# A two-layer graph network on one core: indirect DMAs without a bound, wider pieces in the first product, eight dense units of ten in the middle stage

**Trace summary.** One profiled execution on the slowest core, in us unless ns is written; L12 is line 12 of the kernel. 1 busy time (PEld: TensorE's weight loads), 2 busy tenths in 40 slices (PEclk: granted clock), 3 DMA queues, 4 the chain that ended last, 5 costly groups with the idle time before them and its releaser, 6 DMA issues.

```text
span 4088.8 us, 33658 instructions
## 1 busy us (share of the span) xinstructions
PE 2314.8 (57%) x10718; PEld 1677.4 (41%) x10718; DVE 1740.0 (43%) x3340; ACT 848.0 (21%) x1616; POOL 2036.9 (50%) x2011
## 2 busy tenths in 40 slices
PE   1465666664654555555464667516766666748662
PEld 1344444443443444444353445414555344414341
DVE  3355555567232222223222323203346576866661
ACT  0121221211221212122121222202333112302121
POOL 7535344542445353534445433566555445735566
PEclk9677777876666666657566667756777777758775
DMA  2111111111001010101001000111111100100000
GB/s 50 39 53 53 52 50 55 54 38 51 22 22 27 21 28 21 28 22 27 23 24 26 25 25 23 24 19 21 30 31 33 23 11 18 32 9 27 23 24 9
DMA packets 116559, 121.96 MB, mean 30 GB/s; under 512 B 51152, under 2 KB 82035, under 8 KB 116410
## 3 DMA queue, kind: packets, MB, share of 16 engines
q1 hardware_dynamic: 52413, 91.70, 6.9%
q0 software_dynamic: 64000, 28.40, 4.5%
HBM read 60.15 MB, written 64.31 MB: 30 GB/s over the span
## 4 chain that ended last, share of the span: by engine, by line
PE 31%; another core or an unknown queue 28%; issue 17%; DVE 15%; ACT 6%; SPq 1%; POOL 1%; DVEq 0%; ACTq 0%; DMA 0%; POOLq 0%
PE V L573 7%; PE V L606 5%; PE C L584 4%; PE C L548 4%; PE T L533 4%; DVE var L1294 2%; PE V L802 2%; ACT sq L967 2%; ACT xT L959 1%; DVE region L1325 1%; PE C L580 1%; DVE region L1616 1%; POOL out_rows L516 1%; PE C L544 1%
## 5 line engine op out<-in xcount | busy, mean ns | idle before, releaser
L465 POOL DMA_INDIRECT ring<-in_x,index x800 | 802.6, 1003 | 592.0 <-DMA index<-in_src 280.3
L489 POOL DMA_INDIRECT x_table<-region,index_out x400 | 396.3, 991 | 826.1 <-DVE index_out L1515 711.8
L1294 DVE TENSOR_REDUCE var<-sq 125x16 f32<-125x512 f32 x325 | 221.8, 683 | 1187.8 <-ACT sq L967 659.4
L516 POOL DMA_INDIRECT out_rows<-region,scatter_to x400 | 422.3, 1056 | 343.3 <-DVE region L1463 222.0
L465 POOL DMA_INDIRECT ring<-x_table,index x400 | 412.7, 1032 | 281.6 <-issue 121.8
L967 ACT ACTIVATE sq<-C 125x512 f32<-125x512 f32 x300 | 178.8, 596 | 1472.4 <-remote 862.9
L548 PE MATMUL C<-center,xT 128*125 128x128 f32 x1400 | 246.7, 333 | 412.9 <-issue 202.0
L573 PE MATMUL V<-xT,w_q 128*128 128x500 f32 x600 | 382.5, 776 | 127.5 <-ACT xT L959 120.7
L548 PEld LDWEIGHTS C<-center,xT 128*125 128x125 f32 x1400 | 224.5, 238 | 449.9 <-issue 385.0
L584 PE MATMUL C<-w_c,hid 128*125 128x32 f32 x2400 | 364.0, 313 | 70.2 <-issue 69.2
L606 PE MATMUL V<-region,hT 128*125 128x288 f32 x800 | 279.9, 481 | 207.7 <-DVE region L1387 105.3
(11 more groups left out here) (257 smaller groups left out, 3126.5 us busy)
## 6 DMA issues: line engine op xcount, KB each, us to landing
ring<-in_x,index POOLq DMA_INDIRECT x800
nodes<-in_x SPq DMA_DIRECT2D x25, 500.0 KB
x_table<-nodes SPq DMA_DIRECT2D x25, 500.0 KB
x_plain<-nodes SPq DMA_DIRECT2D x25, 500.0 KB
nodes<-x_plain SPq DMA_DIRECT2D x50, 250.0 KB
out_rows<-nodes SPq DMA_DIRECT2D x50, 250.0 KB
x_table<-region,index_out POOLq DMA_INDIRECT x400
ring<-x_table,index POOLq DMA_INDIRECT x400
```

What stands on the lines that cost most here:

```text
L465: pool.indirect_dma_start(out=ring[0:ROWS, j, s * F:(s + 1) * F], out_offset=None, in_=table, in_offset=bass.IndirectOffsetOnAxis(ap=index ...
L489: pool.indirect_dma_start(out=x1_table[:, :], out_offset=bass.IndirectOffsetOnAxis(ap=index_out[0:ROWS, j, s:s + 1], axis=0), in_=rows_out ...
L516: pool.indirect_dma_start(out=out[:, :], out_offset=bass.IndirectOffsetOnAxis(ap=scatter_to[0:ROWS, e:e + 1], axis=0), in_=diff[0:ROWS, e ...
L1294: v.tensor_reduce(unit(var, k), slots(squares(k)), AX.X, ALU.add).then_inc(var_ready, 1)
```

**Timings so far.**

| what | value |
|---|---|
| time, median of 3 | 4118.72 us (4101.39 to 4133.99) |
| the profiled execution | 4090.57 us, span 4088.8 us |
| granted TensorE clock, mean | 0.705 |
| PE busy | 2314.8 us (57%), 10718 matmuls |
| DVE busy | 1740.0 us (43%) |
| ACT busy | 848.0 us (21%) |
| POOL busy | 2036.9 us (50%), 2011 instructions |
| chain that ended last | PE 31%, another core or an unknown queue 28%, issue 17%, DVE 15% |
| software DMA queue | 64000 packets, 28.40 MB, 4.5% of the 16 engines |

**Reference program.**

```python
h = relu(_layernorm(x))                                    # every node
basis = spline_basis(edge_attr)                            # [E, 9]
messages = einsum('ek,ei,kio->eo', basis, h[src], weight)  # [E, 32]
out = zeros(N, 32).at[dst].add(messages)                   # mean over the edges of each node
x = x + out / maximum(degree, 1) + h @ root_w.T + root_b   # first layer
h = relu(_layernorm(x))
xp = (h @ W_gat).reshape(N, 8, 32)                         # second layer: attention, 8 heads
alpha = leaky_relu(a_src[src] + a_dst[dst])                # the edges and one loop for each node
attn = softmax of alpha over the edges of each dst
h2 = layer_norm(mean over heads of segment_sum(xp[src] * attn) + bias_gat + h)
x = x + layer_norm(relu(h2 @ w1 + b1) @ w2 + b2 + h2)      # feed-forward, then residual
```

**Modification.**

- The gathers and the scatter into the table carry no bound; the scatter of the output rows keeps its own. The surplus partitions get real indices (loaded once from `src`; the table has more rows at its end for their scatter), and three surplus rows more are moved by every such DMA. Since they overwrite the ring's row that holds `root_b`, `root_b` is loaded again for each chunk of the middle stage, and TensorE waits for it.
- The product of the first stage takes ten pieces a chunk in place of 16: eight of 504 columns and two of 288. There are 12 matmuls in place of 16, and ten multiplications on VectorE in place of 16.
- The middle stage does eight units in ten half turns in place of seven (40 in all), the later stage ten in place of 15.
- The first two half turns of the middle stage are put ahead of the end of the first stage, and the degrees are scanned earlier.

```diff
-UNIT_AT = (0, 1, 3, 4, 6, 7, 9)
+UNIT_AT = (0, 1, 2, 4, 5, 6, 7, 9)
-D_SLOTS = (7, 8, 9, 6)
+D_SLOTS = (8, 9, 6, 7)
+PIECES = (((0, 0, 14),), ((0, 14, 28),), ((0, 28, 32), (1, 28, 32)), ((1, 0, 14),), ((1, 14, 28),))
+AHEAD = 2
-    x1_table = nc.dram_tensor("x1_table", [N, F], F32, kind="Internal").ap()
+    x1_table = nc.dram_tensor("x1_table", [N + NB * P * SE + (ROWS - P) * SE, F], F32, kind="Internal").ap()
...
+            def surplus_of_src(j):
+                sp.dma_start(index[P:ROWS, j, :], src[j * 3 * CE:(j + 1) * 3 * CE].rearrange("(r s) -> r s", r=ROWS - P)).then_inc(index_in[j], 16)
...
                     index_load(dst if more else src, b + 1 if more else 0, j, (NB + b + 1) * DMAS)
+                    sp.dma_start(ring[P:ROWS, j, :].rearrange("a (s f) -> a s f", f=F),
+                                 root_b.rearrange("(a b f) -> a b f", a=1, b=1).to_broadcast([ROWS - P, CE, F])).then_inc(root_b_in[j], 16)
...
                         out=ring[0:ROWS, j, s * F:(s + 1) * F], out_offset=None, in_=table,
-                        in_offset=bass.IndirectOffsetOnAxis(ap=index[0:ROWS, j, s:s + 1], axis=0),
-                        bounds_check=last_row, oob_is_err=False).then_inc(ring_dma[j], 16)
+                        in_offset=bass.IndirectOffsetOnAxis(ap=index[0:ROWS, j, s:s + 1], axis=0)).then_inc(ring_dma[j], 16)
...
                         out=x1_table[:, :], out_offset=bass.IndirectOffsetOnAxis(ap=index_out[0:ROWS, j, s:s + 1], axis=0),
-                        in_=rows_out[0:ROWS, j, s * F:(s + 1) * F], in_offset=None,
-                        bounds_check=last_row, oob_is_err=False).then_inc(rows_landed[j], 16)
+                        in_=rows_out[0:ROWS, j, s * F:(s + 1) * F], in_offset=None).then_inc(rows_landed[j], 16)
...
-                    mm(V[bank][0:P, 0:KS * F], hT[:, HE[j], g * P:(g + 1) * P], w0_bd[:, q * KS * F:(q + 1) * KS * F],
-                       start=True, stop=True).then_inc(v_ready, 1)
+                    to = 0
+                    for half, lo, hi in PIECES[q]:
+                        g, n = 2 * pair + half, 4 * KS * (hi - lo)
+                        i = mm(V[bank][0:P, to:to + n], hT[:, HE[j], g * P:(g + 1) * P], w0_bd[:, 4 * KS * lo:4 * KS * hi],
+                               start=True, stop=True, skip_group_check=True)
+                        to += n
+                    i.then_inc(v_ready, 1)
...
                 if "e2" in at:
+                    pe.wait_ge(root_b_in[at["e2"][0]], (b + 1) * 16)
                     product(hT[:, 0, :], root_bd[:, :], plus=ring[0:P + 1, at["e2"][0], :], t_at=t["e2"], frees=ring_used)
...
-            for h in range(HALVES):
+            for h in range(AHEAD):
+                b_turn(0, turn(h, first=True))
...
+            for h in range(AHEAD, HALVES):
                 b_turn(0, turn(h, first=True))
...
-                    for q in range(4):
+                    for q in pieces:
...
-                    v.tensor_copy(index_out[0:P, j, :], scatter_to[0:P, bass.ds(c * CE, CE)]).then_inc(x1_ready, 1)
+                    v.tensor_copy(index_out[:, j, :], scatter_to[:, bass.ds(c * CE, CE)]).then_inc(x1_ready, 1)
...
+                    if last and w == 1:
+                        b_turn(0, turn(0, first=True))
+                    if b == 1 and w == 2:
+                        degrees()
```

More of the change, by code:

```diff
@@ L140, in turn @@
     return {stage: (n, back) for stage, (n, back) in at.items() if not (first and back or last and not back)}
+AHEAD = 2
+T_AHEAD = sum(len(turn(h, first=True)) for h in range(AHEAD))
 def gnn_program(nc, x, src, dst, edge_attr, w0, root_w, root_b, w_gat, att_src, att_dst, bias_gat,
                 w1, b1, w2, b2, g1, be1, g2, be2, out):
-    x1_table = nc.dram_tensor("x1_table", [N, F], F32, kind="Internal").ap()
+    x1_table = nc.dram_tensor("x1_table", [N + NB * P * SE + (ROWS - P) * SE, F], F32, kind="Internal").ap()
     x1_plain = nc.dram_tensor("x1_plain", [P, TN * F], F32, kind="Internal").ap()
@@ L278, in gnn_program @@
         msgs_done = sem("msgs_done")
-        index_set = sem("index_set"); root_b_in = sem("root_b_in"); surplus_in = sem("surplus_in")
+        root_b_in = [sem(f"root_b_in{j}") for j in range(NJ)]; surplus_in = sem("surplus_in")
         block = ctx.enter_context(nc.Block())
@@ L301, in index_load @@
                 sp.dma_start(index[0:P, j, :], rows[b, :, j, :] if isinstance(b, int) else rows[bass.ds(b, 1), :, j, :]).then_inc(index_in[j], 16)
-            sp.dma_start(ring[P:ROWS, :, :].rearrange("a j (s f) -> a (j s) f", f=F),
-                         root_b.rearrange("(a b f) -> a b f", a=1, b=1).to_broadcast([ROWS - P, NJ * CE, F])).then_inc(root_b_in, 16)
-            sp.wait_ge(index_set, 2)
+            def surplus_of_src(j):
+                sp.dma_start(index[P:ROWS, j, :], src[j * 3 * CE:(j + 1) * 3 * CE].rearrange("(r s) -> r s", r=ROWS - P)).then_inc(index_in[j], 16)
             for j in range(NJ):
                 index_load(src, 0, j, None)
+                surplus_of_src(j)
             load(dst_i[0:P, :].rearrange("p (b s) -> p b s", b=NB), edge_slots(dst), edges_in)
@@ L414, in _ @@
                 if w == 0:
-                    for u in range(3, 4):
+                    for u in range(2, 4):
                         sp.wait_ge(unit_out[slot_of(u)], 16 * NB)
@@ L505, in _ @@
                 pool.wait_ge(rows_landed[j], NB * DMAS)
-            gather_phase(x1_table[0:N, :], 2, 2)
+            gather_phase(x1_table[0:N, :], 2 * NB * 16, 2)
             for k in range(SLOTS):
@@ L599, in to_T, with values @@
                 i.then_inc(t_ready, 1)
-            def values(j, g, pieces):
+            def values(j, pair, pieces):
                 for q in pieces:
@@ L630, in dense, with weigh @@
                         to_T(hT[:, k, :], root_bd[:, :], h[k], plus=nodes[0:P + 1, jh, (k - 1) * W:k * W])
-                def weigh(g, *pieces):
+                def weigh(pair, *pieces):
                     if jv is not None:
-                        if g == 0 and pieces[0] == 0:
+                        if pair == 0 and pieces[0] == 0:
                             pe.wait_ge(t_done, old + 1 + CREDIT)
-                        values(jv, g, pieces)
+                        values(jv, pair, pieces)
                 rows_T(0); rows_T(1)
-                weigh(0, 0)
+                weigh(0, 0, 1)
                 t = center_rows(0)
                 dense(1)
-                weigh(0, 1, 2)
                 centred(0, t)
+                weigh(0, 2)
                 t_1 = center_rows(1)
-                weigh(0, 3); weigh(1, 0, 1, 2, 3); weigh(2, 0)
+                weigh(0, 3, 4); weigh(1, 0)
                 rows_T(2)
@@ L646, in a_wave @@
                 centred(1, t_1)
-                weigh(2, 1)
                 dense(2)
-                weigh(2, 2, 3); weigh(3, 0, 1, 2, 3)
+                weigh(1, 1, 2, 3, 4)
                 centred(2, t_2)
@@ L663, in _ @@
             with pe.Fori(0, NB - 1) as b:
-                tq.loop(b, 8 * NJ); cq.loop(b, 3 * NJ); vq.loop(b, 16 * NJ)
+                tq.loop(b, 8 * NJ); cq.loop(b, 3 * NJ); vq.loop(b, 2 * len(PIECES) * NJ)
                 st_t["h0"] = tq.base - lag_t; st.update({k: cq.base - lag for k, lag in lags.items()})
                 a_block(b + 1, False)
-                tq.end(NB - 1, 8 * NJ); cq.end(NB - 1, 3 * NJ); vq.end(NB - 1, 16 * NJ)
+                tq.end(NB - 1, 8 * NJ); cq.end(NB - 1, 3 * NJ); vq.end(NB - 1, 2 * len(PIECES) * NJ)
             st_t["h0"] = tq.base - lag_t; st.update({k: cq.base - lag for k, lag in lags.items()})
@@ L670, in _ @@
             st.clear()
[L673 to L686, removed]
             def b_turn(b, at):
@@ L734, in b_turn @@
                     back_product(xT[:, 2, :])
-            pe.wait_ge(v_done, 12 * NC + CREDIT)
             tq.restart(); cq.restart(); fq.restart()
-            for h in range(HALVES):
+            for h in range(AHEAD):
+                b_turn(0, turn(h, first=True))
+            tq.restart()
+            pe.wait_ge(tails_ready, 1)
+            for k in range(0, 2 * NB, 4):
+                at, bank = tq.next()
+                pe.wait_ge(t_done, tq.room)
+                for i in range(k, min(k + 4, 2 * NB)):
+                    tr = nc.tensor.transpose(T[bank][0:F + 1, (i - k) * P:(i - k + 1) * P], tails[0:P, i * (F + 1):(i + 1) * (F + 1)], ident[0:P, 0:P])
+                tr.then_inc(t_ready, 1)
+            at, bank = tq.next()
+            pe.wait_ge(t_done, tq.room)
+            pe.wait_ge(carry_ready, 1)
+            for i in range(2 * NB):
+                tr = nc.tensor.transpose(T[bank][0:P, i * (F + 1):(i + 1) * (F + 1)], a_carry[i // NB][:, (i % NB) * P:(i % NB + 1) * P], ident[0:F + 1, 0:F + 1])
+            tr.then_inc(t_ready, 1)
+            pe.wait_ge(v_done, 2 * len(PIECES) * NC + CREDIT)
+            tq.restart()
+            for h in range(AHEAD, HALVES):
                 b_turn(0, turn(h, first=True))
@@ L1006, in _ @@
```

(121 more changed lines are left out.)

9 lines of the change are left out of this document (3 added, 6 removed).

**Predicted.** Bursts of indirect DMAs and the computing between them both lie on the path, neither hiding the other. 4118.7 - 48 (bound) - 22 (pieces) - 25 (turns ahead), units about cancelling, gave about 4025 us, range 3830 to 4140 us.

**Outcome.** Change in run time: +1.2%.

The changed kernel takes 4166.96 us (median of 10 runs, 4146.36 to 4186.85) where the kernel before takes 4120.29 us (10 runs, 4079.92 to 4146.46): a ratio of 1.0122, 95% interval 1.0082 to 1.0161. It is slower by about 50 us.

The account below looks back on a forecast made before the run.

Parts of the forecast that it names:

- the missing bound: 1200 gathers and 400 scatters without a bound: 0.03 us off each of 1600 DMAs, 48 us less.
- taking turns: Middle stage: GpSimd's bursts of 32 indirect DMAs and the computing between them alternate on the path, period 64.8 us a chunk.
- The units: 0.2 unit more a chunk: 45 us more in the middle stage, about as much back from five fewer units later.
- The pieces: First stage's multiplications on VectorE in fewer, longer pieces: 6.3 for 7.2 us a chunk, 22 us less over 25 chunks.
- the turns ahead: First half turns done early fill part of ScalarE's 41.7 us wait at the seam: about 25 us less.
- The way to the other side: Later stage set by its gathers, root_b reload landing only after a burst: about 4170 us; chance of slower 0.18.
- the reload of root_b: Middle stage: issued a half turn ahead of its use, costs nothing if it lands in that time.

**Why the prediction was wrong.**

The prediction was 4025 us, a gain on the 4120 us of the kernel before; the changed kernel became slower, 4167 us.

- **Main cause: the gathers without a bound.** The prediction priced the missing bound as 0.03 us off each of 1600 DMAs, 48 us less, since bursts of DMAs and computing follow one another and both lie on the path. GpSimd's part came true: a gather takes 952 ns in place of 1003. The step that failed is that a shorter burst shortens the path by its own saving. With the bound put back and nothing else, the changed kernel takes 0.9864 of before in place of 1.0122. Two more pairs that differ in the bound alone, one with seven units in place of eight and one with a memset behind each gather, give 0.9773 against 1.0105 and 0.9915 against 1.0219. So the missing bound costs 2.6 to 3.4%, some 105 to 140 us, more than the whole loss. Each pair has the bound on the gathers and on the scatter at once. That most of it goes with the gathers is read from the stages: with seven units, the first and the later stage, where only gathers change, are 43 and 61 us longer without the bound, the middle one, which has the scatters too, 27 us.
- **What the prediction read as taking turns.** It took ScalarE's 32.16 us of standing still in the middle stage of the kernel before, during a burst of 32 indirect DMAs, for the computing's wait for its turn. But the square that ended this wait, at 1965.56 us, reads a product whose last matmul is this one:

```profile
1939.48 0.21 PE L584 MATMUL C<-w_c,hid 128*125 128x32 f32 x1 [1.49 <-issue]
```

For the last 26 of the 32 us the product was finished, and by the program the square waits for nothing else. So the engine was held back, with the bound too, and not only waiting for its turn.
- **How it costs.** While GpSimd issues gathers, the computing engines come to a stop for long stretches, and they do so more when the gathers start 1.25 us apart than 1.30: in the first stage the stretches over 6 us sum to 114 to 165 us without the bound and to 50 to 72 us with it. With seven units in both kernels the sums of the first stage differ by 41 us and the stage by 43 us; in the later stage by 18 and 61 us, so there the long stretches are not the whole. TensorE's granted clock is not the reason: it was 0.69 in the later stage of both. With three memsets behind every gather, still without a bound, the mean distance became 1.40 us and the kernel took 0.9692 of before: a slower GpSimd made a faster kernel, so a missing bound need not cost. That run slowed the gathers by breaks, with distances of some 2 to 3.5 us here and there in a chunk, rather than evenly (the common distance was 1.27 us), and no run had such breaks with the bound. So whether the pace, the breaks or in part the form of the DMA counts is not settled, nor what holds the other engines up.
- **The units.** The prediction gave 45 us more in the middle stage and about as much less in the later one. That was right in kind: with the bound in place, five units moved cost 70 us in the middle stage and gave back 65 us in the later. In time the move took 0.2 to 0.9%, which is hardly clear of the noise; alone on the kernel before, 1.0035 (0.9998 to 1.0072), where the one trace shows less given back (the middle stage 1641 us beside 1586, the later 679 beside 692). In the changed kernel's own profile the give-back can't be seen, since the later stage pays for its gathers without a bound (705 us after, 654.5 us with the bound back).
- **The pieces and the turns ahead.** Predicted 22 + 25 us less. With the bound and seven units back, what is left of the change takes 0.9773 of before (0.9688 to 0.9858), some 60 to 130 us less. VectorE's multiplications fell by 17.8 us, near the 22 predicted. The turns ahead hardly shortened the seam between the first two stages: ScalarE's longest wait there fell from 41.7 to 20.6 us, but GpSimd's wait before its first scatter only went from 56.35 to 52.95 us, not 25 us less. Filling one engine's wait was not shortening the path. The rest came from elsewhere: the first stage between two of GpSimd's records took 755 us in place of 792. How the gain divides between pieces, turns ahead and the earlier scans of the degrees wasn't tried.
- **The way to the other side.** The prediction named 4170 us for the case that the later stage is set by its gathers and the reload of root_b lands late. That the time came true was luck, since the reasons did not: the five units were worth 65 to 75 us in the later stage, and with the reload in place, but the bound and seven units back, the kernel was some 2% faster than before.

One after another the steps are 0.977 (what stays of the change), 1.009 (the units, with the bound) and 1.026 (no bound). Their product is 1.012 by the way they are formed, so it tests nothing; it shows the sizes side by side.

**What to carry to other kernels.**

Time that GpSimd saves on indirect DMAs need not be saved on the path when the other engines have work beside them, and can cost more than it saves (here 50 ns a gather less, and over 100 us more): look in the trace at whether they run or stand while the DMAs are issued, and price a change of pace by that, not by the DMA's own length. When a change lessens the busy time of every engine in a stage and the stage stays as long (here 32 us of TensorE and 19 us of GpSimd less, and 3 us of time), look for engines whose input is ready and which still don't start; undoing one part of the change at a time finds the part that does it. A change made of parts with opposite signs should be judged by parts: here the whole was 1.2% slower, and with one of its parts put back 1.4% faster than before.

**What the runs showed of the hardware.**

- A bound on an indirect gather of 128 rows costs GpSimd 0.05 us (1003 and 952 ns), on a scatter 0.01 us (991 and 982 ns). A memset of 0.11 us between two gathers leaves their distance at 1.25 us, as it runs in the 0.30 us between them; the kernel with it still took 1.0219 of before in place of 1.0122.
- Three memsets behind each of 1200 gathers, 220 us of added work on GpSimd, made the kernel 4% faster than the same kernel without them (0.9692 and 1.0122 of before, each on its own chip).
- What is held up is the start of instructions, not their length: ScalarE's square takes 0.60 us in and outside such stretches, and scans of VectorE that wait for nothing start up to 1.1 us late. The DMA engines are 7% busy in one of them, and no instruction packet moves. After a long one TensorE also ran slower: in the stretch of 20.7 us in which TensorE stood still its granted clock was 0.50 (the lower level, 1.2 GHz), and it stayed 0.50 for the next 4.7 us of work. Eight matmuls of 128 columns took 1.91 us there, 1.04 us at 1.00.
- The Trainium skill's page "SBUF — State Buffer", section "Who interferes with whom", states that DMA never contends with a compute engine. As far as that speaks of access to SBUF, the unchanged lengths agree; what holds the starts back, of ScalarE and TensorE above all, these runs don't show.
